# The first pass of a two-stage kernel: x in a ring of ten units, sums of absolute values on ScalarE for its scale, and a new order of work in a pair

**Profiler page.** How to read it: one execution, slowest core, us unless ns; L and a number is a source line. 1 busy time by engine, 2 the same in 40 slices (tenths; PEclk the granted TensorE clock), 3 DMA queues, 4 the chain that set the end, 5 groups by cost and what they waited for, 6 DMA issues and landing times. The chain is left out here.

```text
span 1711.1 us, 22273 instructions
## 1 busy us (share of the span) xinstructions
PE 1488.3 (87%) x8936; PEld 762.4 (45%) x8936; DVE 768.6 (45%) x1607; ACT 474.2 (28%) x677; POOL 123.8 (7%) x168
## 2 busy tenths in 40 slices
PE   1157879898889889889888989999999999999999
PEld 1123435454445445545544545444444444444444
DVE  5979445776776676677677744000000000000000
ACT  3447443334334334343433433000000000000000
POOL 0300000011111111111111100000000000000000
PEclk9678889899999999999999999999999999999999
DMA  6321634334533533543453335743444333334341
GB/s 235 115 90 64 243 132 167 124 116 174 189 139 107 191 141 103 201 148 115 173 194 137 104 125 197 261 126 121 131 126 136 120 126 126 117 124 130 120 130 50
DMA packets 87094, 242.46 MB, mean 142 GB/s; under 512 B 11984, under 2 KB 19920, under 8 KB 82640
## 3 DMA queue, kind: packets, MB, share of 16 engines
q1 hardware_dynamic: 76880, 209.58, 35.1%
q0 software_dynamic: 10112, 31.47, 5.9%
HBM read 135.76 MB, written 105.25 MB: 141 GB/s over the span
## 5 line engine op out<-in xcount | busy, mean ns | idle before, releaser
L559 PE MATMUL bank_x<-wall,comb 128*128 128x512 f16 x2304 | 520.2, 383 | 7.1 <-ACT out_sb L764 4.1
L559 PE MATMUL bank_z<-wall,comb 128*128 128x512 f16 x1536 | 346.2, 382 | 8.6 <-DVE wall L1100 8.6
L559 PEld LDWEIGHTS bank_x<-wall,comb 128*128 128x128 f16 x2304 | 225.8, 99 | 279.5 <-issue 21.4
L559 PEld LDWEIGHTS bank_z<-wall,comb 128*128 128x128 f16 x1536 | 150.1, 98 | 187.6 <-DVE wall L1100 8.5
L1086 DVE SCALAR_TENSOR_TENSOR out_sb<-bank_z,back,out_sb 128x512 f32<-128x512 f32 x32 | 23.9, 748 | 427.1 <-PE bank_z L513 427.1
L559 PE MATMUL bank_y<-wall,comb 128*128 128x512 f16 x768 | 204.3, 426 | 8.8 <-DVE wall L1100 8.8
L559 PE MATMUL raw<-wall,comb 128*128 128x512 f16 x768 | 171.0, 379 | 2.4 <-ACT out_sb L759 2.4
L559 PEld LDWEIGHTS bank_y<-wall,comb 128*128 128x128 f16 x768 | 81.9, 109 | 113.3 <-issue 47.7
L435 POOL DMA_DIRECT2D w_spill<-wall x112 | 75.9, 678 | 660.7 <-DVE wall L1126 658.7
L923 DVE TENSOR_REDUCE x_tops<-x_in 128x1 f32<-128x2048 f32 x32 | 73.1, 2285 | 100.7 <-DMA x_in<-x 100.7
L559 PEld LDWEIGHTS raw<-wall,comb 128*128 128x128 f16 x768 | 75.0, 98 | 93.3 <-issue 2.9
(11 more groups left out here) (154 smaller groups left out, 1226.1 us busy)
## 6 DMA issues: line engine op xcount, KB each, us to landing
x_spill<-comb SPq DMA_DIRECT2D x105, 512.0 KB, 6.6
comb<-x_spill SPq DMA_DIRECT2D x105, 512.0 KB, 3.4
x_in<-x SPq DMA_DIRECT2D x32, 1024.0 KB, 5.4
out<-out_sb SPq DMA_DIRECT2D x111, 256.0 KB, 4.3
w_spill<-wall POOLq DMA_DIRECT2D x112, 128.0 KB, 2.6
wall<-w_spill SPq DMA_DIRECT2D x7, 2048.0 KB, 10.1
wall<-wT SPq DMA_DIRECT2D x8, 1024.0 KB, 7.4
wall<-wT POOLq DMA_DIRECT2D x8, 1024.0 KB, 5.5
```

Source lines behind the costliest of these rows:

```text
L559: mm = nc.tensor.matmul(into[:], left, tile[:, right * NQ:(right + 1) * NQ], start=(opens and k == 0 and part + right == 0), stop=(k == KH ...
```

**Old kernel.**

| measure | value |
|---|---|
| time, median of 3 runs | 1706.02 us (1705.43 to 1710.5) |
| the profiled execution's own time, and its span | 1712.9 us, 1711.1 us |
| TensorE matmul (PE) busy | 1488.3 us, 87% |
| VectorE (DVE) busy | 768.6 us, 45% |
| ScalarE (ACT) busy | 474.2 us, 28% |
| GpSimd (POOL) busy | 123.8 us, 7% |
| mean granted clock of TensorE, of full speed | 0.952 |
| PE busy from 0 to 171 us (start) | 68.9 us |
| DVE busy from 0 to 171 us (start) | 139.2 us |

**Reference program.**

```python
# x [32, 128, 2048], cond and lang [32], w0 [16, 128, 128], W [2048, 2048], Wr [8, 2048], A [8, 16, 2048], B [8, 2048, 16]
x = x + einsum('bct,bcd->bdt', x, w0[cond])                  # layer 0: one 128x128 matrix a batch
base = einsum('btd,od->bto', x, W)
logits = einsum('btd,ed->bte', x, Wr) + 5.0 * one_hot(lang)[:, None, :]
topw, topi = top_k(logits, 2)
gates = sum(one_hot(topi) * softmax(topw)[..., None], axis=-2)
h = einsum('btd,erd->bter', x, A)
lora = einsum('bter,bte,eor->bto', h, gates, B)
out = x + base + 2.0 * lora
```

**Patch.** x is loaded in two halves into a ring of ten units of 512 float32 columns; batch b has its words in the units from 4b+2 on and its float16 parts in the units from 4b on, so that parts overwrite words that have been split. The maximum of absolute values on VectorE becomes four sums of absolute values over 512 columns on ScalarE (`bound_x`), with the constants of scaling moved to suit; the matrix's size becomes column sums by a matmul with ones. The matrix and its parts are double-buffered. The A21 operand shares the place of S2, so S2 is split in the pair's own time, after the second router product. The orders of work of all engines in a pair and at the start are new. At the start the difference T3 moves from GpSimd to VectorE, and the pieces of W wait for all four differences.

```diff
 TOP = 2.0 ** 14
...
+DOWN = 2.0 ** -17
 EXPONENT = 0x7F800000
...
-        x_parts = sb("x_parts", [P, 2, D], F16)
+        x_ring = sb("x_ring", [P, UNITS, NQ], F32)
         full = sb("full", [P, 3, KH * P], F32)
         out_sb = sb("out_sb", [P, 3, NQ], F32)
...
+        def x_words(b, i):
+            return x_ring[:, (4 * b + 2 + i) % UNITS, :]
+
+        def x_half(b, h):
+            u = (4 * b + 2 + 2 * h) % UNITS
+            return x_ring[:, u:u + 2, :]
+
+        def x_part(b, i, part):
+            return x_ring[:, (4 * b + i) % UNITS, :].bitcast(F16)[:, part * NQ:(part + 1) * NQ]
...
         def high(j, ks=slice(0, KH)):
-            return comb[:, j, ks, 0, :] if j < A21 else a21[:, ks, 0, :]
+            return comb[:, S2 if j == A21 else j, ks, 0, :]
 
         def low(j, ks=slice(0, KH)):
-            return comb[:, j, ks, 1, :] if j < A21 else a21[:, ks, 1, :]
+            return comb[:, S2 if j == A21 else j, ks, 1, :]
...
+        b_words = wall[:, 0:4, :].bitcast(F32).rearrange("p t n -> p (t n)")
+        a_words = wall[:, T4 * KH + 4:T4 * KH + 8, :].bitcast(F32).rearrange("p t n -> p (t n)")
+        wr_words = wall[:, T4 * KH + 8, :].bitcast(F32)[:, 0:K * E]
...
         @block.sync
         def _(sp):
             def load_matrix(b):
-                if b:
-                    sp.wait_ge(wc_made, b)
+                if b > 1:
+                    sp.wait_ge(wc_made, b - 1)
                 which = sp.value_load(ids[0:1, 0, b:b + 1], min_val=0, max_val=S - 1)
-                sp.dma_start(wc_in[:], w0[bass.ds(which, 1), :, :].rearrange("a c t -> (a c) t")
-                             ).then_inc(matrix_loaded, 16)
-
-            def load(b):
-                sp.wait_ge(x_low_in, 2 * b)
-                sp.dma_start(x_in[:], x[b]).then_inc(x_loaded, 16)
-                load_matrix(b)
+                sp.dma_start(wc_in[:, b % 2, :], w0[bass.ds(which, 1), :, :].rearrange("a c t -> (a c) t")
+                             ).then_inc(matrix_loaded[b % 2], 16)
+
+            def load_x(b):
+                for h in range(2):
+                    if b > 1:
+                        sp.wait_ge(raw_filled, 4 * (b - 2) + 2 * h + 2)
+                    sp.dma_start(x_half(b, h).rearrange("p u n -> p (u n)"), x[b, :, h * (D // 2):(h + 1) * (D // 2)]
+                                 ).then_inc(x_loaded[b % 2], 16)
...
             for p in range(NP - 1):
                 spill(p, S4)
+                spill(p, S2)
                 store11(0, p)
+                if p + 2 < NP:
+                    load_x(2 * p + 4)
+                    load_matrix(2 * p + 4)
                 spill(p + 1, A11)
                 spill(p + 1, A12)
-                if p + 2 < NP:
-                    load(2 * p + 4)
                 spill_gated(p)
                 store22(0, p)
                 if p + 2 < NP:
-                    load(2 * p + 5)
+                    load_x(2 * p + 5)
+                    load_matrix(2 * p + 5)
+                spill(p + 1, S3)
                 store21(0, p)
-                for j in (S3, A22, S1, S2):
+                for j in (A22, S1):
                     spill(p + 1, j)
                 store12(0, p)
...
-            pool.wait_ge(w_in[2], 16)
-            pool.wait_ge(w_in[3], 16)
-            pool.wait_ge(w_in[5], 16)
-            pool.wait_ge(bound_in, 4)
-            pool.wait_ge(t_made, 1)
-            pool.wait_ge(diagonal_in, 2)
-            nc.gpsimd.tensor_tensor(words(T3), words(B22), words(T3), ALU.subtract).then_inc(t3_made, 1)
...
+                    pe.wait_ge(x_low_in, n + 1)
                     if n >= 3:
                         bank_freed(*divmod(n - 3, 4))
                     for i in range(4):
                         k = 4 * g + i
                         for left, right in ((0, 0), (0, 1), (1, 0)):
                             mm = nc.tensor.matmul(raw[n % 3][:, i * P:(i + 1) * P],
-                                                  x_parts[:, left, k * P:(k + 1) * P], wc_parts[:, right, :],
+                                                  x_part(b, g, left)[:, i * P:(i + 1) * P], wc_parts[:, b % 2, right, :],
...
             def turn_x(b, gated_before, shares_before):
-                pe.wait_ge(x_tops_in, b + 1)
+                pe.wait_ge(x_top_in, b + 1)
                 if b > 0:
                     pe.wait_ge(x_pow_in, b)
                 if shares_before:
                     pe.wait_ge(w_pow_in, shares_before)
                 if gated_before:
                     pe.wait_ge(gated_low_in, gated_before)
-                nc.tensor.transpose(turned, x_tops[:], ident[:]).then_inc(x_turned, 1)
+                nc.tensor.transpose(x_row[:, 0, :], x_top[:], ident[:])
+                nc.tensor.matmul(x_row[:, 1, :], ones[:, 0:1], wc_size[:], start=True, stop=True).then_inc(x_turned, 1)
 
             def spread_x(b):
-                pe.wait_ge(x_diag_in, b + 1)
-                nc.tensor.matmul(spread, ones[:], x_diag[:], start=True, stop=True).then_inc(x_spread, 1)
+                pe.wait_ge(x_most_in, b + 1)
+                nc.tensor.matmul(x_spread_out, down_row[:], x_most[:].bitcast(BF16).rearrange("p (n h) -> p n h", h=2)[:, :, 1],
+                                 start=True, stop=True).then_inc(x_spread, 1)
...
-            pe.wait_ge(consts_made, 2)
+            pe.wait_ge(consts_made, 3)
             turn_x(0, 0, 0)
             spread_x(0)
-            turn_w(0, 1)
-            spread_w(0)
-            turn_w(1, 1)
-            spread_w(1)
-            turn_x(1, 0, 2)
+            turn_x(1, 0, 0)
             spread_x(1)
             layer0(0)
+            turn_w(0, 2)
+            spread_w(0)
+            layer0(1)
             route(0)
-            layer0(1)
+            turn_w(1, 2)
+            spread_w(1)
             turn_w(2, 2)
             spread_w(2)
 
                     product(0, p, M1)
                 turn_gated(2 * p)
                 route(2 * p + 1)
-                product(0, p, M2, {2: lambda: turn_x(2 * p + 3, 2 * p + 1, 3 if p <= NEXT_SHARE else 4),
-                                   7: lambda: spread_x(2 * p + 3)})
+                product(0, p, M2, {0: lambda: turn_x(2 * p + 3, 2 * p + 1, 3 if p <= NEXT_SHARE else 4),
+                                   3: lambda: spread_x(2 * p + 3)})
                 layer0(2 * p + 2)
                 product(0, p, M6)
                 turn_gated(2 * p + 1)
                 product(0, p, M5)
-                if p == NEXT_SHARE:
-                    turn_w(3, 2 * p + 4, 2 * p + 2)
-                    product(0, p, M7, {4: lambda: spread_w(3)})
+                if p + 2 < NP:
+                    product(0, p, M7, {5: lambda: turn_x(2 * p + 4, 2 * p + 2, 3 if p <= NEXT_SHARE else 4)})
                 else:
                     product(0, p, M7)
+                if p + 2 < NP:
+                    spread_x(2 * p + 4)
                 route(2 * p + 2)
                 layer0(2 * p + 3)
-                if p + 2 < NP:
-                    product(0, p, M4, {0: lambda: turn_x(2 * p + 4, 2 * p + 2, 3 if p < NEXT_SHARE else 4)})
-                    product(0, p, M3, {0: lambda: spread_x(2 * p + 4)})
+                product(0, p, M4)
+                if p == NEXT_SHARE:
+                    product(0, p, M3, {0: lambda: turn_w(3, 2 * p + 5, 2 * p + 2), 5: lambda: spread_w(3)})
                 else:
-                    product(0, p, M4)
                     product(0, p, M3)
...
+            def bound_x(b):
+                act.wait_ge(x_loaded[b % 2], 32 * (b // 2) + 32)
+                if b > 0:
+                    act.wait_ge(x_low_in, 4 * b)
+                    act.wait_ge(x_top_in, b)
+                for i in range(4):
+                    idle = x_ring[:, (4 * b + i // 2) % UNITS, :].bitcast(BF16)[:, (i % 2) * NQ:(i % 2 + 1) * NQ]
+                    nc.scalar.activation(idle, x_words(b, i), ACT.Abs, accum_out=x_sums[:, i:i + 1]
+                                         ).then_inc(x_sums_in, 1)
+                act.wait_ge(matrix_loaded[b % 2], 16 * (b // 2) + 16)
+                if b > 0:
+                    act.wait_ge(x_turned, b)
+                nc.scalar.activation(wc_size[:], wc_in[:, b % 2, :], ACT.Abs).then_inc(x_sums_in, 1)
+
             def split_x(b):
                 act.wait_ge(x_scale_in, b + 1)
-                act.wait_ge(raw_filled, 4 * b)
-                for half in x_halves:
-                    nc.scalar.activation(x_parts[:, 0, half], x_in[:, half], ACT.Copy, scale=x_scale[:, 0:1]
+                for i in range(4):
+                    if 4 * b + i > 1:
+                        act.wait_ge(x_low_in, 4 * b + i - 1)
+                    nc.scalar.activation(x_part(b, i, 0), x_words(b, i), ACT.Copy, scale=x_scale[:, 0:1]
                                          ).then_inc(x_high_in, 1)
 
...
-                if p > 0:
-                    act.wait_ge(ra_filled, 2 * p)
+                slot_open(p, S2)
...
-            def split_s(p):
+            def split_a22(p):
```

(219 more changed lines are left out.)

142 lines of the change are left out of this document (74 added, 68 removed).

**Forecast.** The first pass was taken to be bound by TensorE's own work plus two waits in each pair for small operations VectorE feeds late. Terms: 85 + 25 - 15 + 20 = 115 us gained, giving 1591 us, range 1562 to 1632.

**Outcome.** New time over old: 0.9528, so faster.

The changed kernel takes 1628.7 us (1625.63 to 1629.56 in 4 runs), beside 1708.09 us before: ratio 0.9528, 95% interval 0.9509 to 0.9547. The profiled execution took 1629.56 us, with a span of 1627.8 us and a mean granted clock of 0.969.

What follows compares the result with a forecast made beforehand.

Steps and rivals of the forecast that it cites:

- The two waits in front of x's scale: First pass: TensorE's waits of 70.4 and 32.1 us for small operations whose inputs VectorE makes late; 85 us of 102 go.
- The low clock behind the waits: Product into bank_y, after the waits: 426 against 383 ns over 768 matmuls is 33 us, of which 25 come back.
- New waits: First pass: third product waits for S2, 0.8 us in each of 15 pairs, 12 us, plus 3 for rearranged small operations.
- The start, up to 171 us: Before the pass: shorter by the maxima, pays the T3 difference on VectorE; 20 us gained, from TensorE's small busy time.

**Why the prediction was right in its direction and range, and which steps missed.**

In this part, M1 to M7 are the seven products of a pair of batches, which TensorE makes in the order M1, M2, M6, M5, M7, M4, M3; S2 is one of the sums that they read, and an odd or even batch is the second or first one of a pair.

**The main cause.** x now comes in time. With one buffer a batch could be loaded only when the batch before it had been split, and in one pair of the kernel before the load was issued at 748.1 us, VectorE stood idle for x until 753.4 us, and TensorE waited 6.76 us for what followed. In the ring the load waits only for layer 0 of two batches earlier. With every load held back until the batch before it was split, and all else of the change kept, the kernel took 1711.84 us: the gain of 79 us is gone wholly, and ScalarE waited 103.5 us for x from 171 to 1010 us. Held back for the odd batches alone it cost 25.1 us, for the even ones alone 56.9 us. That it is more for the even ones fits the new order, which asks for their scale in M7 in place of M4: with their loads late TensorE waited 47.0 us there. The earlier split of the even batch brings the odd one forward; put back while the loads were late, it raised the wait in front of the odd batch's scale from 21.0 to 75.9 us. So the new order pays only if x is there. Whether early loads would pay as well under the old order is open: no run tried them so.

**The two waits in front of x's scale, 102 us, of which 85 were to go: a little low in size, wrong in the cause of the larger one.** They fell to 3.4 us. But the forecast took the row's name at its word and laid the larger one, 70.4 us behind the split of the gated matrix, to VectorE's order and its maximum. Putting the maximum back on VectorE (1.2 us for each half of x) gave 1645.61 us, so it is worth 16.9 us. Splitting the gated matrix ahead of the maximum in the kernel before, with a store moved ahead of a load, gave 1703.23 us, 6.0 us faster, and left 62.4 us of the same wait under the name of x's maximum. The step that failed is this cause: the load stood behind the split of the batch before, and the name was only the last arrival. That the size of 85 us came out near is luck in so far as the forecast had no term for the load.

For the smaller wait, 32.1 us in front of the product that spreads the even batch's scale, the forecast named the cause that the trace of the kernel before shows. The transpose did not wait; VectorE joined its result 6.4 us later, behind the gates and the next split, and TensorE waited for that:

```profile
726.71 0.28 PE L581 MATMUL ps_g<-ident,x_tops 128*128 128x128 f32 x1
...
733.15 0.28 DVE L934 TENSOR_REDUCE x_most<-ps_g 128x1 f32<-128x128 f32 x1
...
734.34 0.16 PE L585 MATMUL ps_g<-x_diag,ones 128*128 128x2 bf16 x1 [1.53 <-DVE x_diag L936]
```

In the changed kernel the joining follows the transpose, and in the pass no such wait is left. No run put this one move back alone.

**The low clock behind the waits, 25 us: right in kind, 27 us at its place, but not in TensorE's busy time as a whole.** The forecast priced it on the product that follows the waits, the one into bank_y. Its busy time fell from 204.3 to 177.1 us. In the same profile those into bank_x and bank_z rose by 10.7 us together, and TensorE's busy time as a whole fell by 8.7 us only. In the run with the even batches' loads held back the cost can be seen in one place (nine matmuls behind a wait of 5.54 us):

```profile
641.85 0.37 PE L599 MATMUL ps_g<-ident,x_top 128*1 128x128 f32 x1 [5.54 <-DVE x_top L970]
...
642.34 4.02 PE L575 MATMUL bank_x<-wall,comb 128*128 128x512 f16 x9
```

and in the changed kernel, with no wait:

```profile
718.88 2.12 PE L573 MATMUL bank_x<-wall,comb 128*128 128x512 f16 x9
```

The granted clock from 640 to 647 us of the first is 0.52, near the lower level of 1.2 GHz, against 1.00 from 672 to 679 us of the same trace, where nothing waits. The same nine matmuls take 4.02 and 2.12 us, so a wait of 5.5 us costs some 7.4. By the Trainium skill, "TensorE: Matmul & The Clock Gate", section "HAM oscillation — how this bites in real kernels", a wait for data between groups of matmuls can bring the lower clock back for the next group; this case's trace agrees, with 4.02 against 2.12 us.

**New waits, 15 us: 16 us came in the pass, but not there.** The forecast charged 12 us to the third product, M6, which was to wait for S2, and 3 us to rearranged small work. M6 shows no wait for S2. S2's lateness came out before the last quarter of layer 0: ScalarE may write the new A11 (another of the operands) into the words from which S2 is split only when that split is done, so the bank of layer 0's results is emptied late, and the wait in the pass (171 to 1010 us) grew from 6.1 to 22.3 us. In the changed kernel one such place reads, with the last step of the gates, the split of S2, ScalarE's write and TensorE's wait:

```profile
644.69 0.35 DVE L1115 SCALAR_TENSOR_TENSOR gated<-ps_ra,rs,rt 128x128 f32<-128x128 f32 x1
644.96 1.22 DVE L1087 TENSOR_TENSOR comb<-full,comb 128x1024 f16<-128x1024 f32 x1
...
646.25 1.26 ACT L722 ACTIVATE full<-raw,evac 128x512 f32<-128x512 f32 x2 [1.88 <-DVE comb L1087]
...
647.09 0.83 PE L491 MATMUL raw<-wc_parts,x_ring 128*128 128x128 f16 x12 [1.58 <-ACT full L722]
```

With S2 split ahead of the gates the wait was 13.0 us and the kernel took 1611.45 us, 17.2 us less; what the 13.0 us wait for was not tested. The step missed the second waiter on the same event: not TensorE, which reads the new S2, but ScalarE, which writes over the old one.

**The start, up to 171 us, 20 us gained: wrong, 0.6 us.** The first transpose of a gated matrix begins at 100.3 us after 100.9. The estimate was drawn from TensorE's small busy time, which says that there is room and not that the change takes it. The end of the start is set by the weights' bound and differences on VectorE, which was ready for it at 83.56 us after 83.08. VectorE was busy less from 28 to 68 us (24.7 of 40 us against 35.3), and what it saved turned into waits, the longest for GpSimd's diagonal (5.92 us before the second difference). That diagonal, at 66.24 us, waited for a sum of the weights that ScalarE began at 64.17 us, after it had stood idle for 9.12 us until VectorE, behind the first difference, had made the scale of B:

```profile
53.23 4.43 DVE L1227 TENSOR_TENSOR wall<-wall 128x4096 f32<-128x4096 f32 x1 [0.61 <-ACT out_sb L703]
...
68.15 4.43 DVE L1242 TENSOR_TENSOR wall<-wall 128x4096 f32<-128x4096 f32 x1 [5.92 <-POOL wall L425]
...
83.56 0.15 DVE L1042 TENSOR_SCALAR w_tops<-w_fac 128x1 f32<-128x1 f32 x1
```

No run here undid the start alone, so this reading rests on the two traces.

**The sum.** Forecast were 85 + 25 - 15 + 20 = 115 us. Over the whole span, the waits at x's scale fell from 131.2 to 41.0 us (90.2: 99.1 less in the pass, 8.9 more in the start), TensorE's busy time by 8.7, the waits of layer 0 grew from 11.1 to 32.5 us (-21.4, of which 5.2 in the start), and all other idle time together fell by 5.8: 83.3 us. Of the busy time, the small matmul that sums the matrix's columns is new and takes 7.2 us (32 of 224 ns), more than the 3 us set down for rearranged small work. So the miss against 1591 us is the start (20), the busy time (16) and the new waits (6), less what the old waits (5) and the others (6) gave more: some 32 us before rounding. The other 6 us are that the two spans differ by 83.3 us, and the median of after is 77.3 us below the 1706.02 us from which the forecast started.

**What to carry to other kernels.**

When a wait names a small operation on a busy engine, follow that engine's order back to the last instruction in front of which it was idle: here that was a load, and the load's place in the queue was set by one buffer. An order that takes a tile up earlier needs the deeper buffer with it. Here the early order with late loads took 1711.84 us, as slow as the kernel before; early loads with the even batch's split put back took 1644.33 us, and late loads with that split put back took 1805.05 us. Where an operation is moved later, look for every waiter on its event, the freeing of the plane it reads among them.

**What was not expected of the hardware.**

In the kernel before, one VectorE operation at the start took 9.37 us, where the same form takes about 1.2 us elsewhere, beside a GpSimd difference of 8.81 us:

```profile
58.03 8.81 POOL L415 TENSOR_TENSOR wall<-wall 128x4096 f32<-128x4096 f32 x1 [0.17 <-POOL wall L402]
...
58.55 9.37 DVE L1018 TENSOR_TENSOR comb<-full,comb 128x1024 f16<-128x1024 f32 x1
```

On VectorE the difference takes 4.43 us, less than the 8 us or so that VectorE lost beside GpSimd's (an estimate, 9.37 less 1.2), so taking it over should have cost VectorE nothing. By the Trainium skill, "SBUF — State Buffer", section "SBUF: two separate sides", VectorE with two inputs in SBUF and a GpSimd operation that reads SBUF lock a shared pair of ports: the one that starts first has it for its whole instruction, and the other waits it out. The trace agrees: GpSimd's difference ran from 58.03 to 66.84 us, and VectorE's operation, begun at 58.55, ended 1.08 us after it. It did not shorten the start, for the reason given above.

Of the schedule, not of the hardware: late loads of the odd and of the even batches cost 25.1 and 56.9 us alone and 83.1 us together, so they add, while the split of the even batch, put back behind the splits of three other operands (S3, A22 and S2), cost 15.6 us with early loads and 93.2 us with late ones.
